# First cross-attention of a perceiver stack: scores and value mixing by whole batches, and work moved between engines

**Profile.** How to read it: one execution, slowest core, us unless ns; L and a number is a source line. 1 busy time by engine, 2 the same in 40 slices (tenths; PEclk the granted TensorE clock), 3 DMA queues, 4 the chain that set the end, 5 groups by cost and what they waited for, 6 DMA issues and landing times. The chain is left out here.

```text
span 3480.4 us, 84988 instructions
## 1 busy us (share of the span) xinstructions
PE 2842.1 (82%) x28352; PEld 2251.4 (65%) x28352; DVE 2217.9 (64%) x6112; ACT 1615.0 (46%) x4701; POOL 1396.0 (40%) x2320
## 2 busy tenths in 40 slices
PE   7999999999766507995999999999996776674990
PEld 4666666666555407994777787777785665553770
DVE  4777677766599725664767667776765555765442
ACT  4656666666455403332444344444444555663440
POOL 1222222222077760006777677777752221222106
PEclk9999999999888658997999999999997998986995
DMA  2000000000011165652111111111100000002212
GB/s 87 19 18 19 23 18 18 18 18 19 2 48 50 51 214 143 174 165 58 36 29 35 33 29 36 35 34 29 36 17 1 1 0 5 17 17 101 60 51 73
DMA packets 158458, 159.70 MB, mean 46 GB/s; under 512 B 23457, under 2 KB 137377, under 8 KB 157473
## 3 DMA queue, kind: packets, MB, share of 16 engines
q1 hardware_dynamic: 80432, 70.74, 7.1%
q0 software_dynamic: 20480, 41.98, 4.2%
q10 hardware_dynamic: 57328, 44.19, 3.9%
HBM read 103.35 MB, written 53.48 MB: 45 GB/s over the span
## 5 line engine op out<-in xcount | busy, mean ns | idle before, releaser
L1790 ACT ACTIVATE y_prob<-y_ps_s,y_mx 128x514 f32<-128x514 f32 x256 | 176.3, 689 | 452.3 <-DVE y_mx L1998 452.3
L1923 POOL DMA_INDIRECT y_picked<-f_ys,idy x256 | 246.2, 962 | 308.2 <-POOLq L98 265.8
L2298 POOL DMA_INDIRECT f_xs<-acc,f_idx x256 | 264.0, 1031 | 131.3 <-issue 80.7
L83 POOL TENSOR_TENSOR x_px<-x_prob,consts 128x64 f32<-128x64 f32 x256 | 75.7, 296 | 560.3 <-ACT x_prob L1124 560.3
L1604 PEld LDWEIGHTS y_ps_o<-y_v,y_pT 128*128 128x128 f32 x2048 | 250.3, 192 | 59.8 <-issue 42.3
L1604 PE MATMUL y_ps_o<-y_v,y_pT 128*128 128x64 f32 x2048 | 273.5, 277 | 10.9 <-DVE y_om L2091 9.6
L1124 ACT ACTIVATE x_prob<-x_ps_s,x_mx 128x289 f32<-128x289 f32 x512 | 250.3, 495 | 45.9 <-DVE x_mx L1285 42.4
L1292 DVE COPY x_pT<-x_ps_t 128x512 f32<-128x512 f32 x256 | 177.1, 692 | 146.3 <-PE x_ps_t L912 142.1
L1998 DVE TENSOR_REDUCE y_mx<-y_ps_s 128x1 f32<-128x514 f32 x256 | 176.0, 687 | 66.0 <-PE y_ps_s L1576 64.1
L1798 ACT ACTIVATE y_pT<-y_ps_t 128x512 f32<-128x512 f32 x256 | 152.7, 596 | 139.4 <-PE y_ps_t L1590 139.3
L898 PE MATMUL x_ps_s<-x_kT,x_wide 32*128 32x289 f32 x1024 | 195.5, 458 | 3.1 <-issue 3.1
(11 more groups left out here) (489 smaller groups left out, 8372.1 us busy)
## 6 DMA issues: line engine op xcount, KB each, us to landing
fe_xg<-f_xs SPq DMA_DIRECT2D x320, 64.0 KB, 2.2
f_ys<-fe_yk ACTq DMA_DIRECT2D x160, 128.0 KB, 2.3
x_ctxT<-ctx_dram SPq DMA_DIRECT2D x32, 514.0 KB, 3.5
y_ctxT<-ctx_dram SPq DMA_DIRECT2D x32, 514.0 KB, 3.5
f_weights<-w_one_dram ACTq DMA_DIRECT2D x1, 10240.0 KB, 29.6
ge_xg<-g_xs SPq DMA_DIRECT2D x72, 64.0 KB, 1.8
g_ys<-ge_yk ACTq DMA_DIRECT2D x72, 64.0 KB, 1.5
f_xs<-acc,f_idx POOLq DMA_INDIRECT x256
```

The lines of the kernel that those rows point to most:

```text
L1790: ins = act.activation(prob[:, p, :, :], ps_s[:, 2 * p:2 * p + 2, 0:M], ACT.Exp, bias=mx[:, p:p + 1], accum_out=den[:, s, b, p:p + 1])
L1923: pool.indirect_dma_start(out=picked[:, t % 2, k * D:(k + 1) * D], out_offset=None, in_=ys, in_offset=bass.IndirectOffsetOnAxis(ap=idy[:, ...
L2298: pool.indirect_dma_start(out=self.xs, out_offset=bass.IndirectOffsetOnAxis(ap=self.idx[:, t, k:k + 1], axis=0), in_=self.normed[:, t, :], ...
```

**Timings so far.**

- median of the timed runs: 3481.99 us
- time of the profiled execution: 3482.19 us
- its span on the core: 3480.4 us
- TensorE, matmuls busy: 2842.1 us (82%)
- VectorE busy: 2217.9 us (64%)
- ScalarE busy: 1615.0 us (46%)
- GpSimd busy: 1396.0 us (40%)

**Task.**

```python
x = x + _L0_xattn_ref(_layernorm(x, axis=-1), ctx_1024, L0_xattn_qkv_w, L0_xattn_kv_y_w, ...)
...
B, N, C = x.shape
H, D = (HEADS, HEAD_DIM)
scale = D ** (-0.5)
qkv = (x @ qkv_w.T).reshape(B, N, 3, H, D).transpose(2, 0, 3, 1, 4)
q, kx, vx = (qkv[0], qkv[1], qkv[2])
q = rmsnorm(q, q_norm_w)
kx = rmsnorm(kx, k_norm_w)
M = context.shape[1]
kv = (context @ kv_y_w.T).reshape(B, M, 2, H, D).transpose(2, 0, 3, 1, 4)
ky, vy = (kv[0], kv[1])
ky = rmsnorm(ky, k_norm_w)
k = jnp.concatenate([kx, ky], axis=2)
v = jnp.concatenate([vx, vy], axis=2)
attn = jax.nn.softmax(jnp.einsum('bhnd,bhmd->bhnm', q, k) * scale, axis=-1)
out = jnp.einsum('bhnm,bhmd->bhnd', attn, v).transpose(0, 2, 1, 3).reshape(B, N, C)
return out @ proj_w.T + proj_b
```

**Change tried.** A pass of scores takes a whole batch: four matmuls on the four row groups of the array, into all four banks, once the exponentials of the batch before are done. The mixing of a batch is one pass too, on four column groups. The eight units of the maxima, exponentials and transposes stay. On each engine the tile is now a loop of four equal steps, in which batch b's scores, batch b+1's values and batch b+2's keys and key sums have fixed places. Values are kept for four batches and are copied by VectorE instead of ScalarE, as is the transposed own part. GpSimd takes over the square and the norm of the own queries and keys, the spreading of the own values (which ScalarE first copies out of PSUM), the spreading of the inverse sums, the sum over the four own heads (two additions in place of a reduction) and the last addition of the output's parts. The masking of the own head stands ahead of the maxima in the second step, and the moments and norm of x are made two tiles ahead instead of one. The gather and the projection write to the bank of values and key sums. In the diff the lines of the old tile loops, and smaller edits, are left out.

```diff
+        def ahead(t, s, b, n, nxt):
+
+            if b + n < BT:
+                return t, s, b + n
+            return (t + 1, 1 - s, b + n - BT) if nxt else None
...
-            def scores(t, s, u):
-                b, p = divmod(u, 2)
+            def scores(t, s, b):
                 pe.wait_ge(S["k"].sem, S["k"].upto(t, b + 1))
                 pe.wait_ge(S["kx_in"].sem, S["kx_in"].upto(t, b + 1))
-                if S["exped"].given(t, u - 1):
-                    pe.wait_ge(S["exped"].sem, S["exped"].upto(t, u - 1))
-                if u == 0:
+                if S["exped"].given(t, 2 * b):
+                    pe.wait_ge(S["exped"].sem, S["exped"].upto(t, 2 * b))
+                if b == 0:
                     pe.wait_ge(S["q_wide"].sem, S["q_wide"].upto(t))
-                for g in range(2):
-                    gg = 2 * p + g
-                    mine = slice(gg * GW, (gg + 1) * GW)
-                    mm = pe.matmul(ps_s[:, gg, 0:KEYS], wide[mine, s, b, :, :], kT[mine, b % 2, :],
+                for g in range(G):
+                    mine = slice(g * GW, (g + 1) * GW)
+                    mm = pe.matmul(ps_s[:, g, 0:KEYS], wide[mine, s, b, :, :], kT[mine, b % 2, :],
                                    start=True, stop=True)
                 mm.then_inc(S["scored"].sem, 1)
...
-            def mix(t, s, u):
-                b, p = divmod(u, 2)
-                pe.wait_ge(S["pT"].sem, S["pT"].upto(t, u + 1))
+            def mix(t, s, b):
+                pe.wait_ge(S["pT"].sem, S["pT"].upto(t, 2 * b + 2))
                 pe.wait_ge(S["v"].sem, S["v"].upto(t, b + 1))
-                if u == 0:
+                if b == 0:
                     if S["masked"].given(t - 1):
                         pe.wait_ge(S["masked"].sem, S["masked"].upto(t - 1))
                 for c in range(MC):
-                    for g in range(2):
-                        at = (2 * p + g) * GW
-                        mm = pe.matmul(ps_o[at:at + GW, b, :], v[:, b % 2, c, at:at + GW], pT[:, u % 2, g, c, :],
+                    for g in range(G):
+                        mine = slice(g * GW, (g + 1) * GW)
+                        mm = pe.matmul(ps_o[mine, b, :], v[:, b, c, mine], pT[:, g // 2, g % 2, c, :],
                                        start=(b == 0 and c == 0), stop=False, skip_group_check=True)
                 mm.then_inc(S["mixed"].sem, 1)
...
+            def keys(t, s, b, spare=None):
+
+                if b == 0:
                     ctx_wait(pe, t, s)
-                pe.matmul(ps_x[:, 0:M], w("c_k"), ctxT[:, s, j, :], start=True, stop=True)\
+                if spare:
+                    pe.wait_ge(S[spare[0]].sem, S[spare[0]].upto(spare[1]))
+                if S["k"].given(t, b):
+                    pe.wait_ge(S["k"].sem, S["k"].upto(t, b))
+                pe.matmul(ps_x[:, 0:M], w("c_k"), ctxT[:, s, b, :], start=True, stop=True)\
                     .then_inc(S["k_made"].sem, 1)
...
+            def key_sums(t, s, b, spare=None):
+
+                pe.wait_ge(S["k_squared"].sem, S["k_squared"].upto(t, b + 1))
+                if spare:
+                    pe.wait_ge(S[spare[0]].sem, S[spare[0]].upto(spare[1]))
+                if S["v"].given(t, b):
+                    pe.wait_ge(S["v"].sem, S["v"].upto(t, b))
+                pe.matmul(ps_y[:, 0:M], same8, kraw2[:, b % 2, :], start=True, stop=True).then_inc(S["kss"].sem, 1)
...
+            def x_free(t, b):
+                if S["k"].given(t, b + 1):
+                    pe.wait_ge(S["k"].sem, S["k"].upto(t, b + 1))
+
+            def y_free(t, b):
+                pe.wait_ge(S["v"].sem, S["v"].upto(t, b + 1))
...
             def gather(t):
 
                 pe.wait_ge(S["spread"].sem, S["spread"].upto(t))
-                for k in range(2):
-                    for b in range(BT):
-                        mm = pe.matmul(ps_x[:, (k * BT + b) * N:(k * BT + b + 1) * N], om[:, k, b, :, :, :], pick,
-                                       start=True, stop=True)
+                for b in range(BT):
+                    pe.matmul(ps_y[:, b * N:(b + 1) * N], om[:, 0, b, :, :, :], pick, start=True, stop=True)
+                pe.wait_ge(S["spread_last"].sem, S["spread_last"].upto(t))
+                for b in range(BT):
+                    mm = pe.matmul(ps_y[:, P + b * N:P + (b + 1) * N], om[:, 1, b, :, :, :], pick, start=True, stop=True)
                 mm.then_inc(S["o_made"].sem, 1)
...
+                for b in range(BT):
+                    one, two = ahead(t, s, b, 1, nxt), ahead(t, s, b, 2, nxt)
+                    spare_x = (("xT", t + 1), ("qk_kept", t + 1), ("qk_log", t + 1), ("own_kept", t + 1))[b] if nxt else None
+                    spare_y = None
+                    scores(t, s, b)
+                    if b:
+                        turn(t, s, 2 * b - 1)
+                    elif prev:
+                        turn(t - 1, n, UN - 1)
+                    if one:
+                        values(*one)
+                    if nxt:
+                        x_free(one[0], one[2])
+                        if b == 0:
+                            turn_x(t + 1)
+                        elif b == 1:
+                            own_qk(t + 1)
+                        elif b == 2:
+                            own_sums(t + 1)
+                        else:
+                            own_values(t + 1, n)
+                    if b:
+                        mix(t, s, b - 1)
+                    elif prev:
+                        turn_own(t - 1, n)
+                    if two:
+                        keys(*two, spare=spare_x)
+                    if b == 3 and prev:
+                        if one:
+                            y_free(one[0], one[2])
+                        project(t - 1)
+                        spare_y = ("with_bias", t - 1)
+                    if b == 0 and prev:
+                        mix(t - 1, n, BT - 1)
+                        mix_own(t - 1, n)
+                    if b == 2 and prev:
+                        y_free(one[0], one[2])
+                        gather(t - 1)
+                        spare_y = ("o_parts", t - 1)
+                    turn(t, s, 2 * b)
+                    if two:
+                        key_sums(*two, spare=spare_y)
...
+            def square(t, s, b):
+                act.wait_ge(S["k_made"].sem, S["k_made"].upto(t, b + 1))
+                act.activation(kraw2[:, b % 2, :], ps_x[:, 0:M], ACT.Square).then_inc(S["k_squared"].sem, 1)
...
+            def keep_own_values(t, s):
+                act.wait_ge(S["own_made"].sem, S["own_made"].upto(t))
+                if S["o_parts"].given(t - 2):
+                    act.wait_ge(S["o_parts"].sem, S["o_parts"].upto(t - 2))
+                if S["vx"].given(t - 2):
+                    act.wait_ge(S["vx"].sem, S["vx"].upto(t - 2))
+                act.activation(own_v[:, s, :], ps_x[:, 0:D + BT], ACT.Copy).then_inc(S["own_kept"].sem, 1)
...
+                for b in range(BT):
+                    one, two = ahead(t, s, b, 1, nxt), ahead(t, s, b, 2, nxt)
+                    if one:
+                        log(*one)
+                        root(*one)
+                    exp(t, s, 2 * b)
+                    if b == 0 and nxt:
+                        keep_xT(t + 1)
+                    if b == 2 and nxt:
+                        own_logs(t + 1)
+                    if b == 3 and nxt:
+                        keep_own_values(t + 1, n)
+                    exp(t, s, 2 * b + 1)
+                    if two:
+                        square(*two)
+                    if b == 2 and nxt:
+                        own_root(t + 1)
+                    if b == 2 and more:
+                        norm_x(t + 2)
...
+            def spread_values(t, s):
+
+                pool.wait_ge(S["own_kept"].sem, S["own_kept"].upto(t))
+                if S["mixed_all"].given(t - 1):
+                    pool.wait_ge(S["mixed_all"].sem, S["mixed_all"].upto(t - 1))
+                own = own_v[:, s, 0:D].rearrange("p (g k) -> p g k", g=G).unsqueeze(2)
+                pool.tensor_tensor(vx[:, :, :, :], bc(own, (P, G, BT, GW)),
+                                   bc(batch.unsqueeze(1).unsqueeze(3), (P, G, BT, GW)), ALU.mult)\
+                    .then_inc(S["vx"].sem, 1)
...
+            def spread(t, k, src, after, before, done):
+
+                pool.wait_ge(S[after].sem, S[after].upto(t))
+                if S[before].given(t - 1):
+                    pool.wait_ge(S[before].sem, S[before].upto(t - 1))
+                copy(pool, om[:, k, :, :, :, :].rearrange("p b g h d -> p (b g h) d"),
+                     bc(src[:, :, :, :].rearrange("p b g h -> p (b g h)").unsqueeze(2), (P, BT * H, HD)), sh["one"])\
+                    .then_inc(S[done].sem, 1)
+
+            def sum_heads(t):
+                pool.wait_ge(S["masked"].sem, S["masked"].upto(t))
+                if S["o_parts"].given(t - 1):
```

(312 more changed lines are left out.)

165 lines of the change are left out of this document (55 added, 110 removed).

**Estimate beforehand.** TensorE was taken as the bound, 27.4 us a tile; after, a chain gives 4 x 5.6 + 2.8 = 25.2 us, 2.2 less, 70 us over 32 tiles, some left to GpSimd waits: 3420 us, range 3345 to 3490.

**Effect.** The kernel now needs 2.5% less time.

The kernel after took 3394.11 us (median of four runs, 3388.05 to 3398.93), the kernel before 3483.57 us beside it: a ratio of 0.9746 (95% interval 0.973 to 0.9763), 2.5% faster. The forecast was 3420 us, within 3345 to 3490.

The account below looks back on a forecast made before the run.

Parts of the forecast that it names:

- TensorE is the bound before: First cross-attention: TensorE sets the pace in the kernel before, busy 195 of 200 us, VectorE 142, ScalarE 124.
- Four groups take little longer than two: TensorE's passes of scores and mixing: four groups would take little more than two row groups' 0.76 us.
- TensorE loses some 2.5 us a tile in scores and about as much in mixing: TensorE's work per tile: four passes of scores fewer, some 2.5 us, and about as much in mixing.
- TensorE stops setting the pace: First cross-attention after the change: with fewer passes TensorE no longer bounds the loop; a chain through the engines does.
- The chain of one batch is 5.3 us, 5.6 with signals: One batch, from scores through maxima, exponentials, square and key sums to next scores: 5.3 us, 5.6 with signals.
- The gather adds 1.5 us in the third step: Third batch of a tile: the 1.87 us gather, between value copy and key sums, adds 1.5 us.
- Own mixing and own query and key add 1.3 us: Own mixing in a tile's first batch, own query and key in its second: together about 1.3 us more.
- Waits on GpSimd: Over the 32 tiles: some of the 70 us gain was left to waits on GpSimd.
- TensorE falls to its lower clock: TensorE, waiting every batch, runs partly at 1.2 GHz: tile 28 us, about 3500 us; chance of slower 0.17.

**Why the prediction was right, and where a step was off.**

The direction held, and the time lies in the range; but that range, 3345 to 3490 us, was wide enough to hold no change at all. The gain was 90 us where 62 us were forecast. The main cause is that TensorE makes a batch's scores, and its mixing, in one pass of four groups side by side where it needed two passes of two, so that the queue of the engine that set the pace is shorter, in an order in which the lost double buffer (all four score banks are now written at once) does not stop it: with both kinds of pass split in two again, and all else of the change kept, the kernel took 3485 us against 3394, so all of the 90 us hang on the passes. They do not give it alone: both kinds of pass whole in the old order, with the old sharing of work, gave 3459 us. Each against the kernel before that ran beside it (3480 to 3484 us), that makes 24 us from the passes alone, none from the order and the moved work alone (5 us slower), and 90 from both.

- *TensorE is the bound before.* Right. Taking the mixing by whole batches, with nothing else changed, gave 3446 us, 34 us less.
- *Four groups take little longer than two.* Right: four row groups took 0.77 us and two 0.76; a mixing pass on four column groups (16 instructions) took 0.64 us and one on two (eight) 0.63. The Trainium skill, TensorEngine Tiling (Array Packing), Key Properties, says that different tiles of the array can load weights and multiply in parallel; these rows agree.
- *TensorE loses some 2.5 us a tile in scores and about as much in mixing.* Near as work: its busy time went from some 26.4 to 22.1 us a tile, an estimate from its shares (195 and 181 of 200 us) and tiles of 27.1 and 24.4 us. As time gained the two are far from equal, and this is the step that was off. Splitting the mixing alone made a tile 2.4 us longer and the kernel 72 us slower; splitting the scores alone made a tile 0.5 us longer and the kernel 10 us slower. The second passes of scores fill idle time of TensorE (busy 196 of 200 us with them, 181 without); the second mixing passes leave it idle (184 of 200 us). By the timelines this goes by place: the second scores stand ahead of the key product, where TensorE has waits, and the second mixing pass behind it, where it lengthened the third step of a tile from 7.12 to 7.88 us.
- *TensorE stops setting the pace.* Half wrong. In each step of one tile it waits ahead of the key product, 0.2 to 0.7 us in all; behind it, its queue and ScalarE's end together. In one step the square ended at 416.53 us and the key sums started at 416.59 us, right behind TensorE's last transpose (415.87 us for 0.60). It is still busy 181 of 200 us.
- *The chain of one batch is 5.3 us, 5.6 with signals.* Right in its links, a little high: 5.48 us measured, from scores to scores. Two errors in it offset each other in part: from the start of the first maximum to the exponentials that follow the second it took 2.45 us in that step, not 2.67, with VectorE's instructions overlapping by 0.08 to 0.09 us; from the start of the square to the next scores it took 1.22 us, not 0.9, which uses up the 0.3 us for signals.
- *The gather adds 1.5 us in the third step.* Right: 7.12 - 5.48 = 1.64 us.
- *Own mixing and own query and key add 1.3 us.* Too high, and given without a row: the first step took 0.88 us more than the fourth, the second step none (5.48 us). Together a tile was put at 25.2 us; these steps make 24.4 us in the middle of the block, and the mean with the short last tile is 24.20. That 1.0 us, times 32, is the 32 us by which the gain was set too low in its terms, with some 8 us held back for GpSimd on top; the 27.4 us taken for a tile before, where 27.10 was measured, made up for about 10 of these.
- *Waits on GpSimd.* None that count: with the spreading of the inverse sums and the head sums back on VectorE the time was 3389 us, no different, and from 200 to 600 us no other engine is shown waiting for GpSimd.
- *TensorE falls to its lower clock.* It did not: 1.00 from 60 to 800 us, at 181 of 200 us busy. The window taken for the next stage, 900 to 950 us at 0.76, held the end of the first block too, where TensorE was busy 1.4 of 10 us (905 to 915 us); from 915 to 950 us it was 25 of 35 us at 0.80.

Not settled is what in the new order does it. The place of the own-head pass, the value copies on VectorE, the square and norm of the own queries and keys on GpSimd, the own values through ScalarE and GpSimd and the moments and norm of x two tiles ahead were not undone one by one.

**What to carry to other kernels.**

Where small matmuls use a part of the array, put as many independent groups as there are into one pass; if that costs the double buffer, the order must be rebuilt so that no engine stands at the head of its queue for the longest chain, or most of the gain is lost: 24 us with the old order and sharing of work, where TensorE stood up to 1.5 us for the exponentials, against 90 with the new ones. What a pass is worth is best read from its place in the queue and not from its length: four more passes a tile cost 0.5 us ahead of a wait and 2.4 us behind the last wait of a step, though the same pass was not tried at both places. Moving work off an engine that has idle time at that place can bring nothing, however busy it looks: with three pieces of it back on VectorE, which went from 138 to 157 of 200 us busy, the time did not change (3389 and 3394 us).

**What the runs showed of the hardware.**

The product that spreads the own values to 128 x 512 took VectorE 681 ns in the kernel before, reading PSUM, and GpSimd 1041 ns in the kernel after, reading a copy: 1.5 times as long. The Trainium skill, GPSIMD Engine Reference, Engine selection, puts GpSimd at about half VectorE's speed for such two-input work. The gap here is smaller. The spreading of the inverse sums was a copy on VectorE (414 ns) and a product on GpSimd (1040 ns), so those two do not compare the engines; leaving it on GpSimd cost nothing, since nobody waited.

A mixing pass on four column groups took as long as one on two (0.64 and 0.63 us), with twice the instructions: its length did not go by its count.
